# Row maxima of an attention kernel: two PSUM banks taken by one VectorE instruction

## The edit

Bank 0 no longer has a maximum of its own. When bank 1 is ready, one instruction takes the maximum over the 1024 columns of banks 0 and 1. The partial maxima of a row are three instead of four. Where the order on VectorE has bank 0 and bank 1 apart, the merged instruction stands in the place of bank 1.

```diff
+    MAXIMA = BANKS - 1
...
-        qmax = sb("qmax", [P, 2, BANKS])
+        qmax = sb("qmax", [P, 2, MAXIMA])
...
             def bank_max(h, r, bank):
+
+                if bank == 0:
+                    return
                 dve.wait_ge(s_ready, BANKS * (UNITS * h + r) + bank + 1)
-                dve.tensor_reduce(qmax[:, r % 2, bank:bank + 1], score_bank(h, r, bank), AX_X, ALU.max).then_inc(qmax_done, 1)
+                scores = score_pair(h, r, 0) if bank == 1 else score_bank(h, r, bank)
+                dve.tensor_reduce(qmax[:, r % 2, bank - 1:bank], scores, AX_X, ALU.max).then_inc(qmax_done, 1)
 
             def row_max(h, r):
-                dve.wait_ge(qmax_done, BANKS * (UNITS * h + r + 1))
+                dve.wait_ge(qmax_done, MAXIMA * (UNITS * h + r + 1))
```

## What the kernel has to compute

```python
x = x + _layernorm(attn(_layernorm(x)))
x = x + _layernorm(ffn(_layernorm(x)))
# attn, per head
scores = jnp.einsum('bhqd,bhkd->bhqk', q, k) / jnp.sqrt(jnp.float32(D_HEAD))
probs = jax.nn.softmax(scores, axis=-1)
values = jnp.einsum('bhqk,bhkd->bhkd', probs, v)
```

## The kernel as it stood

| | before |
|---|---|
| median of 3 runs | 1266.37 us (1264.9 to 1266.43) |
| profiled execution | 1264.76 us, span 1263.0 us, granted clock 0.994 |
| TensorE matmuls busy | 1223.5 us, 97% |
| VectorE busy | 1015.7 us, 80%, 2245 instructions |
| ScalarE busy | 979.6 us, 78% |
| GpSimd busy | 1063.8 us, 84% |
| chain that ended last | PE 87%, DVE 7%, ACT 3%, issue 2% |

### Its profile

How to read it: one execution, slowest core, us unless ns; L and a number is a source line. 1 busy time by engine, 2 the same in 40 slices (tenths; PEclk the granted TensorE clock), 3 DMA queues, 4 the chain that set the end, 5 groups by cost and what they waited for, 6 DMA issues and landing times.

```text
span 1263.0 us, 18214 instructions
## 1 busy us (share of the span) xinstructions
PE 1223.5 (97%) x6242; PEld 995.5 (79%) x6242; DVE 1015.7 (80%) x2245; ACT 979.6 (78%) x1505; POOL 1063.8 (84%) x662
## 2 busy tenths in 40 slices
PE   6879999999999999999999999999999999997998
PEld 5657878878787878788787878787887878786998
DVE  6887978888788879788887878787888888786553
ACT  5777878788887888787888878887878788784664
POOL 5588988998999989899989989999989898683664
PEclk9999999999999999999999999999999999998999
DMA  4462636546363737365463627363644636464001
GB/s 117 100 138 57 143 72 127 105 99 130 69 135 68 147 61 151 72 128 105 95 134 69 134 57 147 73 144 79 127 100 102 125 76 122 107 144 138 10 26 34
DMA packets 69796, 128.43 MB, mean 102 GB/s; under 512 B 34700, under 2 KB 55052, under 8 KB 57032
## 3 DMA queue, kind: packets, MB, share of 16 engines
q0 software_dynamic: 14800, 103.82, 40.2%
q1 hardware_dynamic: 54904, 23.46, 7.2%
HBM read 21.23 MB, written 6.41 MB: 22 GB/s over the span
## 4 chain that ended last, share of the span: by engine, by line
PE 87%; DVE 7%; ACT 3%; issue 2%; DMA 0%; POOL 0%; POOLq 0%; DVEq 0%; ACTq 0%
PE ps_s L640 55%; PE ps_x L640 28%; DVE qmax L1283 4%; PE ps_s L737 4%; ACT probs L1045 1%; DVE v_lo L1231 1%; ACT v_hi L988 1%; DVE stats L1185 0%; DVE half_scale L1278 0%; ACT probs L968 0%; DVE negmax L1287 0%; DMA acc<-in_x 0%; POOL rstd L436 0%; ACT ffn_raw L1129 0%; PE ps_s L870 0%
## 5 line engine op out<-in xcount | busy, mean ns | idle before, releaser
L1283 DVE TENSOR_REDUCE qmax<-ps_s 128x1 f32<-128x512 f32 x1024 | 685.8, 686 | 149.2 <-PE ps_s L640 148.3
L1045 ACT ACTIVATE probs<-ps_s,negmax 128x1024 f32<-128x1024 f32 x512 | 566.8, 1113 | 176.8 <-DVE negmax L1287 175.9
L524 POOL TENSOR_TENSOR pool_sum<-probs,pool_sum 128x2048 f32<-128x2048 f32 x95 | 466.0, 4905 | 1.2 <-ACT probs L1054 1.0
L640 PE MATMUL ps_s<-k_hi,q_hi 128*128 128x512 f32 x1024 | 405.7, 396 | 15.2 <-ACT probs L1045 13.0
L640 PE MATMUL ps_s<-k_lo,q_hi 128*128 128x512 f32 x1024 | 400.4, 391 | 0.0
L640 PE MATMUL ps_s<-k_hi,q_lo 128*128 128x512 f32 x1024 | 400.0, 391 | 0.0
L640 PEld LDWEIGHTS ps_s<-k_hi,q_hi 128*128 128x128 f32 x1024 | 192.9, 188 | 74.3 <-ACT probs L1045 35.7
L640 PEld LDWEIGHTS ps_s<-k_hi,q_lo 128*128 128x128 f32 x1024 | 192.9, 188 | 41.8
L510 POOL TENSOR_SCALAR probs<-probs,rinv 128x2048 f32<-128x2048 f32 x95 | 208.0, 2189 | 17.9 <-DVE rinv L1298 17.8
L640 PEld LDWEIGHTS ps_s<-k_lo,q_hi 128*128 128x128 f32 x1024 | 193.1, 189 | 35.2
L1054 ACT ACTIVATE probs<-probs,rinv 128x2048 f32<-128x2048 f32 x95 | 190.5, 2006 | 5.5 <-DVE rinv L1298 5.5
(11 more groups left out here) (187 smaller groups left out, 1961.2 us busy)
## 6 DMA issues: line engine op xcount, KB each, us to landing
dma_sum<-probs POOLq DMA_DIRECT2D x95, 1024.0 KB, 7.0
w_quantised<-quantised POOLq DMA_DIRECT2D x12, 296.0 KB, 2.8
acc<-in_x SPq DMA_DIRECT2D x4, 512.0 KB, 5.2
wq_raw<-in_w_qk SPq DMA_DIRECT2D x16, 128.0 KB, 2.5
wk_raw<-in_w_qk SPq DMA_DIRECT2D x16, 128.0 KB, 2.8
wv_raw<-in_w_v SPq DMA_DIRECT2D x16, 128.0 KB, 7.7
wo_raw<-in_w_o SPq DMA_DIRECT2D x16, 128.0 KB, 7.4
ffn_raw<-in_w SPq DMA_DIRECT2D x8, 256.0 KB, 3.3
```

The costliest lines, as they stand in the source:

```text
L524: pool.tensor_tensor(pool_sum[:, :], probs[:, buffer(h, u), :], pool_sum[:, :], ALU.add).then_inc(pool_added, 1)
L640: ins = pe.matmul(ps, a, b, start=first and i == 0, stop=last and i == n - 1)
L1045: act.activation(probs[:, buffer(h, r), j * PAIR:(j + 1) * PAIR], score_pair(h, r, j), ACT.Exp, bias=negmax[:, r % 2:r % 2 + 1], scale=1.0 ...
L1283: dve.tensor_reduce(qmax[:, r % 2, bank:bank + 1], score_bank(h, r, bank), AX_X, ALU.max).then_inc(qmax_done, 1)
```

## A guess before measuring

TensorE, busy 97%, was taken to set the pace, with only 35.7 us of waits to gain. Terms 8 + 3 - 2 = +9 us gave 1275 us, range 1266 to 1284; faster 0.10, same 0.15, slower 0.75.

## Measured

The kernel now needs 0.97% more time.

| | before | after |
|---|---|---|
| median | 1266.4 us (1264.9 to 1268.1, 4 runs) | 1278.37 us (1278.07 to 1279.41, 4 runs) |
| profiled execution's span | 1263.0 us | 1276.5 us |
| VectorE busy | 1015.7 us, 2245 instructions | 995.0 us, 1989 instructions |
| weight loads waiting for ScalarE's exponentials | 35.7 us in 43 waits | 57.6 us in 101 waits |
| one head, from one column sum to the next | 69.57 us | 70.49 us |

The kernel is 12.0 us slower; the ratio is 1.0097, with a 95% interval of 1.0084 to 1.0109. VectorE has 256 instructions less and is busy 20.7 us less. The granted clock is 0.994 in both. The profiled execution of before was a quick one (1264.76 us, 1.6 us under its median; that of after 1278.31 us), so a difference of spans reads about 1.6 us above one of medians.

A forecast was written before the change was run, and what follows sets the result against it.

The forecast's parts named there:

- no gain was to be had: Whole kernel: TensorE is busy 97%, so no gain can exceed its 35.7 us of waits for exponentials, in 43 waits.
- 2 us off for rows in which VectorE lags: Rows where VectorE lags: merged maxima save about 0.06 us each, 256 times, taken as 2 us less in all.
- the other way that the prediction named: Row 6's wait has slack in most heads; VectorE's savings shorten ScalarE waits by about 4 us: 1262 us; faster given 0.10.
- the slack that it supposed for row 6: Row 6, most heads: its wait was supposed to have slack that the head shown does not show; no size given.
- Row 5 as the main term: Row 5, projection between banks 0 and 1: TensorE's wait grows 0.5 us in each of 16 heads, 8 us.
- The sum of 1.22 + 0.64 + 0.64: Row 5's three maxima, the merged one first: about 0.5 us longer than the 2.05 us of the last three before.
- Rows 9 and 13: Row maximum 0.5 us later in row 9, mostly covered by a projection after bank 3: 0.1 us a head each, 3 us in all.
- Row 10: Four maxima at TensorE's pace of 0.68 us: ends 0.5 us later, but a projection in the next row hides it.

## Review

### Why the prediction was right, and where its sizes were not

**The main cause.** The kernel went from 1266.4 to 1278.4 us because bank 0 is no longer reduced before bank 1 is ready. (A row is a tile of 128 queries; a head has 16, each with four banks of scores.) The merged maximum starts when bank 1 is ready, and in rows 4, 5 and 10, where banks 2 and 3 follow at once, and 9 and 13, where VectorE comes late to the pair, the row maximum ends 0.35 to 0.47 us later (2.42 instead of 2.05 us of maxima in row 5, 2.40 instead of 1.93 us in row 9). ScalarE's exponential and the bank that TensorE may overwrite come late with it. That this is the cause was shown from both sides: with four narrow maxima as before, but the first moved beside the second, the kernel took 1282.2 us; with the merge kept only in the other eleven rows, it took 1266.2 us, the time of before. In ten of those the row maximum is not later at all; row 14's comes 0.45 us later, and a projection and an output that TensorE does next cover it.

**That no gain was to be had** was right. TensorE was busy 97% and its waits for exponentials came to 35.7 us; VectorE's busy time fell by 20.7 us and bought nothing. The prediction still took 2 us off for rows in which VectorE lags. That term was nothing: in the eleven rows where the merge does no harm it changed the time by -0.35 us, with an interval that spans zero. So falls the other way that the prediction named, in which the savings shorten the waits and bring the time to 1262 us; and the slack that it supposed for row 6 in most heads is not there, as with the merge in row 5 alone every head after the first took 0.3 to 0.4 us longer. The Trainium skill, page "Perfetto Trace Analysis", section "Optimizing Scalar/DVE Operations", says both halves of this: grouping into larger operations can help if the engine is saturated, and if it is not saturated but causes bubbles on other engines, breaking instructions up may let work finish sooner. The traces agree: VectorE at 80% is not saturated, and with its maxima grouped TensorE has 101 waits for exponentials instead of 43.

**Row 5 as the main term**, 0.5 us a head and 8 us in all, was right in its mechanism and too large. With the merge in row 5 alone a head took 0.37 us longer, and the kernel 3.7 us (spans: 5.2 us). The sum of 1.22 + 0.64 + 0.64 = 2.50 us left out how far the instructions overlap: the next maximum starts 1.14 us after the wide one and 0.60 us after a narrow one, and only the last counts with its full 0.69 us, so the three end after 2.42 us, 0.37 us more than the 2.05 us of before; the 0.45 us of the sum was also rounded up to 0.5. In the full change row 5 adds only 0.25 us, since TensorE had already lost 0.11 us after row 4. And it counts in 15 heads, not 16: the first has larger waits of its own, and its column sum came no later than before.

**Rows 9 and 13**, taken at 0.1 us each because a projection after bank 3 covers most of 0.5 us, were undersized: the row maxima came 0.47 and 0.41 us later, the projection covered about half of it, and TensorE fell back by 0.22 and 0.20 us. With the merge in these two rows alone the kernel took 4.4 us more (3.2 to 6.5) instead of 3.

**Row 10**, said to end 0.5 us later and to be hidden by the projection in the next row, was the step that failed. It ended 0.37 us later. In the full change it costs 0.13 us a head, at bank 0 of row 13. With the merge in rows 4 and 10 alone a head took 0.48 us longer and the kernel 6.0 us; 0.11 us of the 0.48 is row 4's, and 0.16 us is lost right behind the projection that was to hide it, at bank 2 of row 11. For the rest, the prediction looked for the next bank of TensorE and left out ScalarE's queue: after row 10 it has two exponentials, a 2.0 us scaling and two more without a gap, and hands a late start on. **Row 4** was not counted at all and costs 0.11 us.

The forecast of 1275 us came out near 1278.4 us because its errors partly cancel. With the places as the traces of the whole change show them, in 15 heads, row 5 costs 0.25 x 15 = 3.8 us (8 predicted), rows 9 and 13 cost 0.39 x 15 = 5.9 us (3 predicted), row 10 costs 0.13 x 15 = 2.0 us and row 4 0.11 x 15 = 1.7 us (none predicted), and the savings are none (2 us predicted). That makes 13.2 us, before rounding, instead of 9. The profiled spans went up by 13.5 us, the medians by 12.0 us; before's profiled execution was 1.6 us quicker than its median.

### What to carry to other kernels

An engine that works a stage behind the one that sets the pace, as VectorE here, is judged less by how many instructions it runs than by the time from the last piece of input to its result: what can be done before the last pieces arrive should stay in pieces. Merge only where the trace shows idle time behind the merged instruction and no queue that passes a late start on; here eleven rows of sixteen could bear it, and it was worth nothing there. To size such a change, line up the two ends (when the last input comes and when the consumer needs the result) row by row, and follow a delay through every engine's queue, not only to the next wait.

### What was not expected of the hardware

- Back to back, a maximum over 512 columns of PSUM holds VectorE for 0.60 us of its 0.69 us, and one over 1024 for 1.14 us of its 1.22 us. Merging two saves about 0.06 us, although a line through 157 ns for 4 columns and 686 ns for 512 has 0.15 us at zero columns: so 0.09 us of what an instruction costs beyond its columns overlaps with its neighbour. In the same place, merged and narrow maxima differed by 3.8 us in the whole kernel (1278.4 against 1282.2 us).
- The Trainium skill, page "VectorE: DVE Perf Modes", section "The TRN2 errata — SBUF-src ops pay a fixed extra latency per instruction", gives 120 + columns cycles at 0.96 GHz for a PSUM source. An estimate from these figures is 0.66 us for 512 and 1.19 us for 1024 columns; the traces have 0.687 and 1.218 us, so its slope agrees and its fixed part is about 0.03 us short.
- The delays of separate places did not add: the merge in row 5, in rows 9 and 13, and in rows 4 and 10 cost 0.37, 0.45 and 0.48 us a head, and all of them together 0.92 us, because TensorE, put back after one late maximum, makes the next row's later banks later, and the lateness of that row's own maximum then counts for less (at bank 2 of row 6 the kernel was 0.37 us behind before, with row 5 merged alone and with all rows merged).
